# A planned order of VectorE's jobs, two row buffers, and casts at other steps, in an eight-core attention and expert layer

### What does this kernel compute?

```python
x = x + linear_attention(layernorm(x))           # elu+1 features, 16 heads, Wq Wk Wv Wo
h = layernorm(x)                                 # input y of the second layer, and its residual
y = h + mla(rmsnorm(h, g1))                      # q = h@Wq, c = h@Wdkv, k = c@Wuk, v = c@Wuv
                                                 # causal softmax over 2048 keys, 16 heads of 64, then @Wo
logits = rmsnorm(y, g2) @ gate_w                 # 8 experts
top_v, top_i = top_k(logits, 2); gates = softmax(top_v)
moe = sum over the 2 chosen experts of gate * (silu(z @ w1[e]) @ w2[e])   # 1024 -> 2048 -> 1024
out = x + y + moe
```

### Which lines change?

Five things are changed. A planner simulates VectorE beside TensorE's steps, picks at each step any tail item whose inputs are ready (up to 1.6 parts a step instead of 1.42), and yields both TensorE's plan and VectorE's order of jobs. The row tile alternates between two buffers, scrF and half of stg. The order of casts is another, five of them start at steps 8, 30, 55, 85 and 115, and the last expert's (expert 5) are made in eight pieces: four behind the first five gathers of tokens, two behind each of the first two blocks. The load of expert 7's W1 moves behind the first SiLU of block 0, and GpSimd waits for the last output tile (dOut3) later. A one-element SiLU is run ahead of the first block.

```diff
-CAST_ORDER = [0, 7, 1, 6, 2, 5, 3, 4]
+CAST_ORDER = [0, 7, 1, 2, 3, 6, 4, 5]
...
+    XS = [stg[:, 2048:4096].bitcast(F32), scrF]
...
-    RATE = 1.42
+    RATE = 1.6
+    STEP = 0.97
+    COST = {"heads": 0.95, "t": 0.75, "tl": 0.6, "y": 0.7, "zt": 0.75, "lg": 0.25, "choose": 2.8, "rank": 2.9,
+            "hot": 1.1, "tab": 0.75, "z": 1.75, "rows": 1.05}
+    MARGIN = 0.5
...
+        def run_vector(until):
+            nonlocal free
+            while True:
+                can = [(0 if j[0] == "heads" else 1, r, j) for j, r in ready.items() if r <= max(free, 0.0) and allowed(j)]
...
+                job = min(can)[2]
+                del ready[job]
+                order.append(job)
+                free += COST[job[0]]
+                finish(job, free)
...
+        for n in range(NSTEP + 100):
+            now = n * STEP
+            run_vector(now)
+            credit = min(credit + RATE, 3.0) if n < NSTEP - 9 else 8.0
+            at = min(n, NSTEP - 1)
+            while credit >= 1.0:
+                if current is None:
+                    can = [it for it in pending if may_start(it, now)]
+                    if not can:
+                        break
+                    current = min(can, key=lambda it: max(made[p] for p in after_jobs(it)))
+                    pending.remove(current)
+                    ti.append(current)
+                plan[at] = plan.get(at, []) + [(current, part)]
...
         def rows_begin(qt):
             v.wait_ge(sm["dYr%d" % (qt % 4)], 16 * (qt // 4 + 1))
-            if qt > 0:
-                v.wait_ge(sm["g_res"], qt)
-                v.wait_ge(sm["v_z"], qt)
-            v.tensor_scalar(out=scrF, in0=A4f[:, qt % 4, :], scalar1=mv2[:, 2 * qt:2 * qt + 1],
+            if qt == 0:
+                v.wait_ge(sm["dPad"], 32)
+            if qt >= 2:
+                v.wait_ge(sm["g_res"], qt - 1)
+                v.wait_ge(sm["v_z"], qt - 1)
+            v.tensor_scalar(out=XS[qt % 2], in0=A4f[:, qt % 4, :], scalar1=mv2[:, 2 * qt:2 * qt + 1],
...
-        for n in range(NSTEP):
-            for t, b in HEADS_AT.get(n, []):
-                heads_out(t, b)
-            for it in ending(n):
-                consume(it)
+        for kind, x, y in ORDER:
+            if kind == "heads":
+                heads_out(x, y)
+            elif kind == "rows":
+                rows_begin(x)
+            elif kind == "z":
+                expert_input(x)
...
-        a.wait_ge(sm["dCast7"], 32)
-        a.dma_start(out=W1R[1].rearrange("p (k n) -> p k n", n=ED),
-                    in_=wb1[7 * 128:8 * 128, :].rearrange("p (k n) -> p k n", n=ED)).then_inc(sm["dFirst3"], 16)
...
+        a.activation(out=sqJ[:, 0:1], in_=rs1[:, 0:1], func=AF.Silu)
...
+                if i == 0 and n == 0:
+                    a.wait_ge(sm["dCast7"], 32)
+                    a.dma_start(out=W1R[1].rearrange("p (k n) -> p k n", n=ED),
+                                in_=wb1[7 * 128:8 * 128, :].rearrange("p (k n) -> p k n", n=ED)).then_inc(sm["dFirst3"], 16)
...
+        def cast_piece(j):
+            e = CAST_ORDER[-1]
+            if j < 4:
+                o = wb1[e * 128:(e + 1) * 128, j * 2 * ED:(j + 1) * 2 * ED].rearrange("p (k n) -> p k n", n=ED)
+                i = wd["w1"][e, j * 256:(j + 1) * 256, :].rearrange("(k p) n -> p k n", p=128)
...
+            g.dma_start(out=o, in_=i).then_inc(sm["dCast%d" % e], 16)
...
-        CASTS = {8: 9, 30: 10, 64: 11, 104: 12, 148: 13, 196: 14, 240: 15}
+        CASTS = {8: 9, 30: 10, 55: 11, 85: 12, 115: 13}
...
-            return 7 if SLOT[i] == 1 else min(BLOCK[i] + 1, NE)
+            return NE if SLOT[i] == 1 else min(BLOCK[i] + 1, NE)
...
-                    g.wait_ge(sm["dCast%d" % e], 32)
+                    g.wait_ge(sm["dCast%d" % e], 128 if e == CAST_ORDER[-1] else 32)
...
-        for q in range(4):
+        for q in range(3):
             g.wait_ge(sm["dOut%d" % q], 16 * 4)
...
         for i in range(AHEAD):
             tokens(i)
+        for j in range(4):
+            cast_piece(j)
...
+            else:
+                g.wait_ge(sm["dOut3"], 16 * 4)
             g.indirect_dma_start(out=out, out_offset=Row(ap=tokI[:, BLOCK[i]:BLOCK[i] + 1], axis=0), in_=ysc[i % YB],
                                  in_offset=None, compute_op=ALU.add).then_inc(sm["dY"], 16)
             if i in NEXT:
                 weights2(NEXT[i])
+            if i < 2:
+                for j in range(2 * i + 4, 2 * i + 6):
+                    cast_piece(j)
```

More of the change, by code:

```diff
@@ L244, in build @@
     PARTS = {"t": 2, "y": 8, "zt": 2, "lg": 1, "rank": 1, "tab": 2, "tl": 3, "yl": 6}
[L246 to L254, removed]
-        for t in range(NT - 1):
[L256 to L288, removed]
@@ L290, in build @@
-    RATE = 1.42
-    def tail_plan():
-        plan, ended = {}, {}
-        i, part, credit = 0, 0, 0.0
-        for n in range(NSTEP):
-            credit = min(credit + RATE, 3.0)
-            while i < len(TI) and credit >= 1.0 and (part > 0 or earliest(TI[i], ended) <= n):
-                plan[n] = plan.get(n, []) + [(TI[i], part)]
+    RATE = 1.6
+    STEP = 0.97
+    COST = {"heads": 0.95, "t": 0.75, "tl": 0.6, "y": 0.7, "zt": 0.75, "lg": 0.25, "choose": 2.8, "rank": 2.9,
+            "hot": 1.1, "tab": 0.75, "z": 1.75, "rows": 1.05}
@@ new lines, in build, with tail_schedule, after_items, after_jobs @@
+    MARGIN = 0.5
+    def tail_schedule():
+        ended, made, ti, plan, order = {}, {}, [], {}, []
+        pending = []
+        for t in range(NT - 1):
+            pending += [("t", t, 0), ("y", t, 0), ("y", t, 1), ("zt", t, 0), ("lg", t, 0)]
+        for g in range(4):
+            pending += [("rank", g, 0)] + [("tab", g, k) for k in range(len(GROUPS[g]))]
+        pending += [("tl", NT - 1, 0), ("yl", NT - 1, 0), ("yl", NT - 1, 1)]
+        def after_items(it):
+            kind, x, y = it
+            if kind == "t":
+                return [("y", x - 1, 1)] if x > 0 else []
+            if kind == "tl":
+                return [("y", x - 1, 1)]
+            if kind in ("y", "yl") and y == 1:
+                return [(kind, x, 0)]
+            if kind == "zt" and x > 0:
+                return [("lg", x - 1, 0)]
+            return []
+        def after_jobs(it):
+            kind, x, y = it
+            if kind == "t":
+                return [("heads", x, 2)]
+            if kind == "tl":
+                return [("heads", x, 1)]
+            if kind == "y":
+                return [("t", x, 0), ("rows", x, 0)]
+            if kind == "yl":
+                return [("tl", x, 0)]
+            if kind == "zt":
+                return [("z", x, 0)]
+            if kind == "lg":
+                return [("zt", x, 0)]
+            if kind == "rank":
+                return [("choose", x, 0)] + ([("hot", GROUPS[x - 1][-1], 1)] if x > 0 else [])
+            return [("hot", GROUPS[x][y], 1)]
+        ready = {("rows", 0, 0): 0.0, ("rows", 1, 0): 0.0}
+        free = 0.0
+        def finish(job, now):
+            made[job] = now
+            kind, x, y = job
+            if kind == "y" and y == 1:
+                ready[("z", x, 0)] = now + 3.6
+            elif kind == "z" and x + 2 < NT:
+                ready[("rows", x + 2, 0)] = max(now, made[("y", x, 1)] + 6.2)
+            elif kind == "lg" and x == GROUPS[GROUP_OF[x]][-1]:
+                ready[("choose", GROUP_OF[x], 0)] = now
+            elif kind == "rank":
+                if x == 0 or ("tab", x - 1, len(GROUPS[x - 1]) - 1) in made:
+                    ready[("hot", GROUPS[x][0], 0)] = now
+            elif kind == "hot" and y == 0:
+                ready[("hot", x, 1)] = now
+            elif kind == "tab":
+                if y + 1 < len(GROUPS[x]):
+                    ready[("hot", GROUPS[x][y + 1], 0)] = now
+                elif ("rank", x + 1, 0) in made:
+                    ready[("hot", GROUPS[x + 1][0], 0)] = now
+        def allowed(job):
+            kind, x, y = job
+            if kind == "choose" and x > 0:
+                return ("rank", x - 1, 0) in made
+            if kind == "z" and x >= 3:
+                return ("zt", x - 3, 0) in ended
+            if job in ti:
+                return ti.index(job) == 0 or ti[ti.index(job) - 1] in made
+            return True
+        def run_vector(until):
[3 more added lines that the diff above has]
+                if not can:
+                    later = [r for j, r in ready.items() if allowed(j) and r > free]
+                    if not later or min(later) >= until:
+                        return
+                    free = min(later)
+                    continue
+                if free >= until:
+                    return
+                job = min(can)[2]
[3 more added lines that the diff above has]
+                finish(job, free)
+        def may_start(it, now):
+            if it[0] == "yl" and any(p[0] != "yl" for p in pending):
+                return False
+            if any(p not in ended for p in after_items(it)):
```

(80 more changed lines are left out.)

### What did one profiled run look like?

How to read it: one execution, slowest core, us unless ns; L and a number is a source line. 1 busy time by engine, 2 the same in 40 slices (tenths; PEclk the granted TensorE clock), 3 DMA queues, 4 the chain that set the end, 5 groups by cost and what they waited for, 6 DMA issues and landing times.

```text
span 1547.6 us, 35039 instructions; the slowest of 8 cores (1512.7 to 1547.6 us)
## 1 busy us (share of the span) xinstructions
PE 1329.1 (86%) x14360; PEld 830.9 (54%) x14360; DVE 492.7 (32%) x1031; ACT 540.4 (35%) x671; POOL 335.1 (22%) x391
## 2 busy tenths in 40 slices
PE   2999978899997777777878729999999979996997
PEld 1445423444444545445545417677777756774775
DVE  3730476872243234435433641111111101110110
ACT  1742533221235667667678502111111111111111
POOL 2340100354000101111011022232332322322321
PEclk9999999999999899888899859999999989998998
DMA  9999999999999999996665994372473693379246
GB/s 208 207 118 110 125 110 110 188 191 112 140 152 111 123 146 145 156 155 107 127 95 112 192 321 130 85 233 53 80 243 61 156 343 81 55 234 291 44 106 193
DMA packets 66459, 230.11 MB, mean 149 GB/s; under 512 B 12992, under 2 KB 14016, under 8 KB 63872
## 3 DMA queue, kind: packets, MB, share of 16 engines
q0 software_dynamic: 53776, 172.55, 66.7%
q1 hardware_dynamic: 12240, 46.93, 9.7%
q10 hardware_dynamic: 288, 8.39, 1.7%
HBM read 520.39 MB, written 109.31 MB: 407 GB/s over the span
## 4 chain that ended last, share of the span: by engine, by line
PE 71%; DMA 10%; DVE 8%; issue 7%; ACT 3%; POOL 0%; DVEq 0%; POOLq 0%; ACTq 0%; SPq 0%
PE PO L695 16%; PE PSQ L677 14%; PE PSQ L360 7%; PE PO L533 6%; PE PSQ L513 5%; DMA accT<-wb,N 5%; PE PO L565 4%; PE PSQ L469 4%; PE PSQ L448 3%; DMA N<-wb,N 2%; PE PSQ L416 2%; PE PSQ L465 2%; PE PSQ L477 2%; PE PSQ L473 2%; DMA N<-aWk 1%
## 5 line engine op out<-in xcount | busy, mean ns | idle before, releaser
L1252 ACT ACTIVATE N<-PSQ 128x1024 bf16<-128x1024 f32 x272 | 267.8, 1027 | 121.8 <-PE PSQ L513 90.0
L1275 ACT ACTIVATE N<-PSQ 128x512 bf16<-128x512 f32 x156 | 93.1, 597 | 506.2 <-PE PSQ L677 506.2
L677 PE MATMUL PSQ<-A,accT 128*128 128x128 bf16 x2688 | 157.8, 222 | 5.2 <-DMA accT<-wb,N 4.2
L677 PEld LDWEIGHTS PSQ<-A,accT 128*128 128x128 bf16 x2688 | 156.0, 99 | 10.4 <-issue 5.9
L695 PE MATMUL PO<-accT,N 128*128 128x512 bf16 x672 | 148.4, 379 | 12.9 <-DMA accT<-wb,N 12.1
L513 PE MATMUL PSQ<-N 64*128 64x128 bf16 x2176 | 127.1, 234 | 31.9 <-issue 22.9
L533 PE MATMUL PO<-accT,N 128*128 128x66 bf16 x2176 | 125.8, 203 | 23.0 <-issue 21.9
L1149 DVE TENSOR_SCALAR N<-PO,N 128x512 f32<-128x512 f32 x78 | 55.0, 746 | 279.2 <-PE PO L695 279.2
L1504 POOL DMA_INDIRECT out<-N x39 | 63.2, 1621 | 353.3 <-DVE N L1149 316.7
L677 PE MATMUL PSQ<-A,N 128*128 128x128 bf16 x2304 | 133.2, 220 | 7.2 <-DMA N<-wb,N 7.2
L695 PE MATMUL PO<-N 128*128 128x512 bf16 x576 | 130.8, 386 | 9.8 <-DMA N<-wb,N 9.8
(11 more groups left out here) (248 smaller groups left out, 1616.6 us busy)
## 6 DMA issues: line engine op xcount, KB each, us to landing
wb<-w POOLq DMA_DIRECT2D x16, 4096.0 KB, 72.7
accT<-x SPq DMA_DIRECT2D x16, 512.0 KB, 10.8
out<-accT SPq DMA_DIRECT2D x16, 512.0 KB, 16.3
A<-out SPq DMA_DIRECT2D x16, 512.0 KB, 11.8
out<-A SPq DMA_DIRECT2D x16, 512.0 KB, 14.7
accT<-wb ACTq DMA_DIRECT2D x1, 4096.0 KB, 15.2
N<-wb ACTq DMA_DIRECT2D x1, 4096.0 KB, 28.8
accT<-wb SPq DMA_DIRECT2D x2, 2048.0 KB, 22.9
```

The source lines that it names most:

```text
L677: ins = pe.matmul(out=QB[n][:, m * 128:(m + 1) * 128], lhsT=W1R[s][:, u:u + 128], rhs=xT[i % 2][:, kc * 128:(kc + 1) * 128], start=(m == 0 ...
L1252: a.activation(out=PT[n % NP], in_=PSQ[:, (n % 2) * 1024:(n % 2) * 1024 + 1024], func=AF.Exp, scale=0.125).then_inc(sm["a_exp"], 1)
L1275: a.activation(out=hidT[i % 2][:, n * 512:(n + 1) * 512], in_=QB[n], func=AF.Silu).then_inc(sm["a_silu"], 1)
```

### What were the times without the change?

| what | before |
| --- | --- |
| time, median of 3 runs | 1552.26 us (1550.68 to 1556.51) |
| the profiled execution: its own time, span | 1549.16 us, 1547.6 us (core 3, the slowest; the others 1512.7 to 1544.2) |
| busy share: PE, ACT, DVE, POOL | 86%, 35%, 32%, 22% |
| granted TensorE clock, mean over the span | 0.937 |
| 480 to 560 us: PE busy, clock, DMA share | 60.44 us, 0.89, 1.01 |
| 560 to 640 us | 61.44 us, 0.88, 1.00 |
| 640 to 720 us | 67.19 us, 0.87, 0.83 |
| 720 to 800 us | 62.49 us, 0.84, 0.65 |
| all waits of PE for DVE, 480 to 880 us | 22.7 us |
| last leftover attention tail work on PE | to 887.6 us |
| end of the first gather of tokens | 923.5 us |
| block 0: start to end on PE | 925.6 to 943.0 us |

### What was predicted before the run?

Attention was taken as bounded by no single engine, with TensorE losing time in waits; -15 - 13 - 8 - 8 + 20 = -24 us gave 1528 us, range 1502 to 1553.

### Faster or slower?

New time over old: 1.0161, so slower.

The kernel after takes 1577.39 us (median of 4 runs, 1576.55 to 1581.47) against 1552.26 us before: a ratio of 1.0161, 95% interval 1.0128 to 1.0194. It is slower, by 25 us; the forecast was 1528 us. The profiled execution took 1577.73 us, with a span of 1576.1 us on core 3.

The account below looks back on a forecast made before the run.

Parts of the forecast that it names:

- The pieces, forecast at +20 us: First expert blocks: weight gathers stand behind pieces of the last expert's casts in GpSimd's shared queue, +20 us.
- Attention, forecast at 44 us less: Causal attention, 480 to 888 us: gives back 44 us, from terms of -15, -13, -8 and -8.
- The waits for VectorE: Attention: two row buffers and a take-what-is-ready VectorE order remove about two thirds of TensorE's 22.7 us of waits, -15 us.
- The 27 us at the end: Attention's end, 861 to 888 us: more router parts per step and free choice among them save about half, -13 us.
- the casts' leaving: Later attention tiles: moving one expert's two casts out of attention shortens TensorE's issue waits, -8 us.
- The clock, forecast at 8 us less: Attention, granted clock 0.84 to 0.89: with fewer gaps the clock falls less, -8 us.
- The way to the other side: Blocks 1 to 3: pieces delay by 145 us less 45 computed, attention gives 44: about 1608 us; half that delay, 1558.
- the chance of 0.12: Whole kernel: chance given to the change being slower by over 0.5%.
- The 72.7 us a cast: Each of one expert's two casts taken at 72.7 us, 145 us for both at full length.

### Why was the prediction wrong?

**The main cause.** The change made the kernel 1.6% (25 us) slower because the last expert's two casts, made in eight pieces among the first expert blocks, cost about 45 us there. Together with the 13 us that a moved load of weights cost in the same blocks, this is more than the 31 us by which block 0 began earlier. With the casts left out altogether the kernel took 0.9869 of the time before, with them in pieces 1.0161. The pieces need time that the stage does not have. From 930 to 956 us only GpSimd's queue moved data, 3.25 MB of results in 26 us at a DMA share of 1.01; at that rate the pieces' 8.4 MB are an estimated 68 us of full DMA engines. The second four of them, with some gathers, ran from 956 to 998 us at a share of 0.95, which for all eight gives an estimate of 80 us. In the kernel before, blocks 0 to 2 ran for 52 us at a DMA share of 0.38, which leaves some 32 us free. The difference, 36 to 48 us as an estimate, agrees with the measured 45. After, from 888 to 998 us, the DMA share was 0.98.

**The pieces, forecast at +20 us: this step failed.** It named the right place and the right wait, a weight gather behind the pieces in GpSimd's queue, but gave the +20 no working, and the cost was about 45 us. It read block 1 as waiting 4.7 us in the kernel before; that was the time to landing of the gather, and TensorE waited 1.7 us for it. After, the largest single wait was 51.0 us, for a gather that has nothing to move. Queue order only decides who waits: with the gathers of blocks 1 and 2 left out, the pieces still in place, block 4 waited 51.9 us instead and the time was 1583.81 us; with larger plain copies on SyncE's queue, and no pieces, no block on core 3 waited over 18.4 us but the time was 1653.15 us. The Trainium skill, page "DMA: Bandwidth & Descriptors", section "Issuing engines are not separate DMA queues", says that DMAs started by any engine end up on the same 16 DMA engines and interleave there. The copies on SyncE's queue agree: the weight gathers on GpSimd's queue passed in 17 to 31 us up to 1010 us, instead of 57.1 behind pieces, and the stage was still late.

**A term that was not in the sum: the moved load.** The forecast passed over the load of expert 7's W1 (4 MB), moved from ahead of block 0 to behind its first SiLU. There it runs beside the gathers of the first blocks: without pieces, block 1 began 28 to 32 us behind block 0 with the load moved, and 16 to 17 us with it put back. That is 13 of the 58 us that the first three blocks lost. The move also had a gain that the forecast passed over: the first gather of tokens no longer ran beside this load, and TensorE waited 5.6 to 8.1 us for it instead of 8.2 to 14.5. Over the runs used, the mean time of the eight cores was 12 us above the kernel before with the load moved (casts in attention) and 2 us with it put back, so the move cost about 10 us in all.

**Attention, forecast at 44 us less: block 0 began 31 us earlier (mean of the cores; 37 on the slowest), but from other sources.** Only 22 of the 31 us came before the end of attention; the other 9 came behind it, some 6 of them with the moved load. The waits for VectorE were to shrink by 15 us and did shrink by 18.7. That alone was worth nothing that shows. With the plan and the buffers, but all casts kept in attention, attention's last projection ended at 887 us on the mean, against 883 before: the waits for VectorE fell to 0.8 us and the issue waits of TensorE rose from 53.1 to 70.4 us. The 27 us at the end, where VectorE and TensorE take turns, were to shrink by 13: in the last 27 us of the tail TensorE was busy 19.4 us before and 22.1 after, so some 3 us came from there. The forecast gave the casts' leaving 8 us; it was worth 13 us on the old plan and 27 us on the new one, where the issue waits then fell from 70.4 to 51.2. The old plan spread its casts up to step 240, the new one ended them by 190, so a few microseconds may be due to that; it was not tried apart.

**The clock, forecast at 8 us less.** Over 480 to 890 us the granted clock was 0.87 before and 0.88 after, between its two levels of 1.2 and 2.4 GHz and nearer to the upper one in both. So little of the 8 us can have come. In the 71 us of the long wait it was 0.62, and 0.50, the 1.2 GHz level, from 930 to 956 us, when TensorE did nothing. Block 1's first product ran 9.81 us after it against 7.31 us for those at full clock: the stall cost a little more than its own length.

**The end of the range.** The way to the other side was said to be the pieces at their full length, with 1608 us, or 1558 us at half of it. The measured 1577 lay between: the mechanism was known and the chance of 0.12 for it too small. The 72.7 us a cast that it went by were times to landing in attention; on full engines the two casts took an estimated 68 to 80 us together, and not 145.

**The plan with two buffers, whole.** With casts back in attention and the load back in its place the kernel took 1.0016 of the time before (0.9970 to 1.0062): no measurable difference. The one-element SiLU and the later wait for the last output tile were in it too and were not tried apart.

**Left open.** From block 3 to the end the kernels with the new plan took 563 to 564 us on the mean of the cores, and those with the old one 556 to 557. It is not the moved load: with it put back the stretch took 563 us, and 564 with it moved, on the same chip. More waits for weights stand in it (34.9 us on core 3 after, against 28.5 before), but what causes it was not isolated.

### What carries over to other kernels?

Before moving a transfer to a stage that looks idle, compare its time on full DMA engines with that stage's length times its free DMA share: 68 to 80 us did not fit into 32. Look also at what stands behind it in its queue, though taking that away only hands the wait on. And when two changes act on one stage, the plan and the traffic here, run each alone: shorter waits for one engine (22 us with all casts in attention) turned into other waits until the traffic left.

### What did the runs show of the hardware that was not expected?

A weight gather that moves nothing took 57.1 us to land behind the pieces (60.9 on core 0). Without them the same gather took 17.9 us beside the moved load of 4 MB, and 3.7 to 3.9 us with that load put back.

TensorE's waits that the profile puts down to nothing follow the traffic of the casts: in attention 53.1 us with nine casts on the old plan, 39.5 us with seven; on the new plan 70.4 with nine and 51.2 with seven (core 3; means of the eight cores up to 880 us: 53.4 and 42.6, 71.0 and 55.0). They mostly come in pieces of 2 to 5 us. The page of the profile lists an instruction queue on the DMA engines (q8, 118 packets, 1.93 MB); that these waits are for instructions behind casts fits, but no run isolates it.

A cast from float32 to bfloat16 within HBM costs more than the size of its result tells: the pieces took 26 us of full engines for 3.25 MB of results (930 to 956 us), some 8 us a MB. The plain float32 copies within HBM took 79% of the engines for 7.54 MB in 50 us (950 to 1000 us, with the copies in place of the pieces), some 5 us a MB. As the cast reads two bytes for each that it writes, its cost for each byte read is no higher; which side sets it was not tried. The Trainium skill, page "DMA: Bandwidth & Descriptors", section "SWDGE vs HWDGE vs iDMA", ties a cast in a DMA to GpSimd's queue; here every cast is issued there, and no run tried another.
